# Macaron block (MoE, attention, MoE) on one core: where TensorE issues a pair's scores and V within a step

## What was changed

The scores of pair p move from ahead of V and of the transposes to behind them, directly ahead of Z; V stands between the transposes of head 0 and the middle piece. The lists of the other engines, the waits and the buffers stay as they are.

```diff
                     if valid(nb):
                         take(b, "g", np_, 0 if p + 1 < NPAIR else 1)
                         pe_g(nb, np_, par if p + 1 < NPAIR else 1 - par)
+                    pe_transpose_probs(b, p, 0)
+                    if valid(b):
+                        pe_v(b, par, p)
+                    if p in MIDDLE:
+                        middle(b, par, p)
+                    pe_transpose_probs(b, p, 1)
                     if valid(b):
                         g = at(b, p)
                         pe.wait_ge(qk_ready, g + 1)
...
                                 if c == 1:
                                     ins.then_inc(scores_ps, 1)
-                        pe_v(b, par, p)
-                    pe_transpose_probs(b, p, 0)
-                    if p in MIDDLE:
-                        middle(b, par, p)
-                    pe_transpose_probs(b, p, 1)
                     zb, zp = back(b, p, 3)
                     if valid(zb):
                         g = at(zb, zp)
```

## What the kernel has to compute

```python
# the reference, shortened
def attn(x, w_q, w_k, w_v, w_o):
    q, k, v = (einsum('bsd,hdk->bhsk', x, w) for w in (w_q, w_k, w_v))
    scores = einsum('bhqk,bhmk->bhqm', q, k) / 8
    z = einsum('bhqm,bhmk->bhqk', softmax(scores, -1), v)
    return x + merge_heads(z) @ w_o

x = x + 0.5 * moe_ffn(layernorm(x))      # 4096 tokens, 8 experts, gelu
x = x + attn(layernorm(x))
x = x + 0.5 * moe_ffn(layernorm(x))
```

## Baseline

| | kernel before |
|---|---|
| time of the profiled execution | 822.5 us |
| its span | 820.0 us |
| PE busy | 760.7 us (93%), 5674 matmuls |
| DVE / ACT / POOL busy | 582.7 / 590.3 / 471.6 us |
| mean granted TensorE clock | 0.957 |

### One profiled run, no edit

The page is one execution under the profiler, slowest core; times in us unless marked ns, Lnnn a source line. Parts: engine busy times, 40 slices in busy tenths (PEclk is TensorE's granted clock), DMA queues, the critical chain, the costliest instruction groups (busy, mean ns, idle before and its releaser), DMA issues.

```text
span 820.0 us, 18238 instructions
## 1 busy us (share of the span) xinstructions
PE 760.7 (93%) x5674; PEld 572.6 (70%) x5674; DVE 582.7 (71%) x1700; ACT 590.3 (72%) x1854; POOL 471.6 (58%) x397
## 2 busy tenths in 40 slices
PE   5864979999999999999999999999999999998794
PEld 3833946777777777777777777777777777776384
DVE  6751528568787787878787877877888787857362
ACT  3651318879788888887888888797978888886231
POOL 4773524655656566656565757565666566565243
PEclk8575999999999999999999999999999999999897
DMA  8951510000000000000000000000000000000130
GB/s 237 327 179 57 174 50 6 3 7 2 28 2 26 2 26 0 26 1 23 0 23 8 12 6 10 7 11 8 10 9 7 9 1 9 2 9 1 53 91 26
DMA packets 38051, 30.48 MB, mean 37 GB/s; under 512 B 4539, under 2 KB 34958, under 8 KB 37985
## 3 DMA queue, kind: packets, MB, share of 16 engines
q1 hardware_dynamic: 32448, 23.14, 9.8%
q0 software_dynamic: 4096, 5.94, 2.2%
q10 hardware_dynamic: 1440, 0.69, 0.3%
HBM read 15.41 MB, written 18.97 MB: 42 GB/s over the span
## 4 chain that ended last, share of the span: by engine, by line
PE 54%; issue 16%; POOL 16%; DVE 7%; DMA 3%; ACT 2%; ACTq 1%; POOLq 0%; DVEq 0%; SPq 0%
PE SC L1101 10%; PE Z L1123 9%; PE PT L1021 7%; POOL shared L639 7%; PE PJ L1005 4%; POOL zl L625 4%; POOL disp L353 3%; PE Z L1035 3%; PE PJ L1043 2%; PE PJ L1006 2%; PE PJ L1007 2%; PE PJ L1044 2%; PE PJ L1045 2%; ACT shared L721 1%; PE PJ L414 1%
## 5 line engine op out<-in xcount | busy, mean ns | idle before, releaser
L639 POOL TENSOR_TENSOR shared<-shared,rsum 128x1024 f32<-128x1024 f32 x128 | 243.0, 1898 | 232.3 <-DVE rsum L877 190.9
L721 ACT ACTIVATE shared<-SC,nbias 128x256 f32<-128x256 f32 x512 | 236.9, 473 | 0.0
L868 DVE TENSOR_REDUCE nbias<-SC 128x2 f32<-128x512 f32 x256 | 164.4, 683 | 88.9 <-PE SC L1101 88.9
L1021 PE MATMUL PT<-ident,shared 128*128 128x128 f32 x1024 | 148.0, 274 | 2.6 <-POOL shared L639 2.6
L1101 PE MATMUL SC<-QK 64*128 64x256 f32 x1024 | 145.2, 402 | 0.8 <-ACT shared L721 0.8
L1123 PE MATMUL Z<-X 128*64 128x256 f32 x1024 | 138.8, 392 | 0.2 <-ACT zf L736 0.2
L1021 PEld LDWEIGHTS PT<-ident,shared 128*128 128x128 f32 x1024 | 117.3, 142 | 3.7 <-POOL shared L639 3.7
L721 ACT ACTIVATION_READ_ACCUMULATOR shared<-SC,nbias 128x1 f32 x512 | 105.7, 206 | 0.0
L716 ACT ACTIVATE QK<-PJ 128x512 f32<-128x512 f32 x128 | 76.5, 598 | 39.7 <-PE PJ L1007 39.7
L1101 PEld LDWEIGHTS SC<-QK 64*128 64x128 f32 x1024 | 88.2, 186 | 23.3 <-issue 1.3
L625 POOL TENSOR_TENSOR zl<-zf,zh 128x256 fp32r<-128x256 f32 x128 | 93.5, 731 | 6.8 <-ACT zf L736 6.7
(11 more groups left out here) (175 smaller groups left out, 1557.7 us busy)
## 6 DMA issues: line engine op xcount, KB each, us to landing
disp<-empty SPq DMA_DIRECT2D x8, 516.0 KB, 6.8
wqk<-disp SPq DMA_DIRECT2D x12, 258.0 KB, 2.9
X<-in_x_dram SPq DMA_DIRECT2D x4, 512.0 KB, 6.9
ewo<-in_wo_dram SPq DMA_DIRECT2D x8, 256.0 KB, 8.3
x_dram<-shared SPq DMA_DIRECT2D x4, 512.0 KB, 7.4
X<-in_wi_dram SPq DMA_DIRECT2D x8, 256.0 KB, 5.6
shared<-x_dram SPq DMA_DIRECT2D x16, 128.0 KB, 2.1
out_dram<-r_row SPq DMA_DIRECT2D x16, 128.0 KB, 1.8
```

What stands on the lines that cost most here:

```text
L639: nc.gpsimd.tensor_tensor(v, v, bc(rsum[q][:], SEQ), ALU.mult).then_inc(prob_ready, 1)
L721: ins = nc.scalar.activation(prob[p % 4][:, h, c, :], SC[p % 2][h][:, c * SEQ:(c + 1) * SEQ], ACT.Exp, bias=nbias[p % 4][:, k:k + 1], accu ...
L868: nc.vector.tensor_reduce(nbias[p % 4][:, 2 * h:2 * h + 2], SC[p % 2][h][:].rearrange("p (c k) -> p c k", c=2), AX.X, ALU.max, negate=True ...
L1021: ins = nc.tensor.transpose(PT[h][:, j * SEQ + c * P:j * SEQ + (c + 1) * P], prob[tp % 4][:, h, c, j * P:(j + 1) * P], ident[:])
```

## A guess before measuring

A loop closing within each step bounds the kernel: eight steps 50.8 + 3.1 + 1.8 + 1.0 = 56.7 us per batch against 39.9. Adding 235 us (14 batches) and 22 (first two) to about 822 gave 1078 us, range 1045 to 1115.

## Measured

The kernel now needs 31.9% more time.

The changed kernel takes 1084.5 us (median of 4 runs, 1082.64 to 1088.46) against 822.85 us of the kernel before (4 runs). The ratio is 1.319, 95% interval 1.315 to 1.323. The profiled execution's span is 1081.8 us with a mean granted clock of 0.927.

A forecast was written before the change was run, and what follows sets the result against it.

The forecast's parts named there:

- a loop through three engines: Attention, TensorE, VectorE and GpSimd: scores behind the transposes make a path closing within one step, about 6.35 us.
- plain step: Attention step without extras: 2.8 us transposes to scores, 3.35 us maxima to product, some 0.2 us more; about 6.35 us.
- step 3: Fourth of a batch's eight attention steps, counted from 0: adds 3.1 us output projection and 1.8 us routing to the loop.
- routing: Step 3, between maxima and GpSimd's product: the product also waits for it, put at 1.8 us.
- hand-overs: Between the engines in each attention step: some 0.2 us added to the 2.8 and 3.35 us.
- output projection: TensorE in step 3: lies in the loop too and adds 3.1 us.
- The clock: TensorE: clock stays full in the sum; a drop through the new gaps would lie much further up, above 1,200 us.
- other middle pieces: Middle pieces of a batch besides the output projection and routing: an estimated 1.0 us per batch.
- first two batches: Start of the kernel, ahead of the 14 full batches: some 22 us more in all.

## Review

### Why the prediction was right

**The main cause.** With the scores behind the transposes, the step is no longer set by TensorE's work but by a loop through three engines that closes once a step: transposes of p-1, V, transposes, scores of p+1, VectorE's maxima of p+1, and only behind them its reciprocals of p, GpSimd's product of p, the transposes of p. It takes 5.95 us in a plain step of the changed kernel, where a step took 4.6 us before. The kernel went from 822.9 to 1084.5 us. Moving the scores alone made it 1036.3 us (one run), moving V alone 849.5. With TensorE's changed order kept, and VectorE taking the reciprocals (and step 3's routing) ahead of the maxima, it took 893.0 us, so 191 of the 262 us hung on VectorE's order of two things. The Trainium skill, "TensorE: Matmul & The Clock Gate", section "Architectural detail: the array is 16× 32×32, not 1× 128×128", says that VectorE works its queue strictly in order; these traces agree, since in a plain step of the changed kernel the last exponential ended at 548.77 and the reciprocals of its sums started only at 550.17, at the end of the maxima.

**The sum of the plain step.** The prediction put 2.8 us from the transposes to the end of the scores, 3.35 us from the maxima to the end of the product, and 0.2 us for hand-overs, 6.35 in all. Measured were 2.54, 3.35 and 0.06, 5.95 in all. It added the full durations of matmul groups, but in the trace a group's record runs on beside the next group's (the first transposes last 0.66 us, and V starts after 0.41), and the spans between two starts already hold their hand-overs. So each step was put 0.4 us too long, 3.2 us a batch.

**Step 3.** It was put at 6.35 + 3.1 for the output projection + 1.8 for the routing = 11.25 us; it took 11.11, with 3.4 us for the projection (5.95 instead of 2.54 us from the transposes to the maxima) and 1.7 us for the routing (3.18 instead of 1.46).

**The clock.** The prediction left TensorE's clock full in its sum and put a drop above 1,200 us. In a batch read from the trace, step 3 ends in a wait of 3.27 us for GpSimd's product, and the granted clock of the following 5.1 us is 0.50, that is 1.2 of 2.4 GHz. The transposes, V, middle piece and scores of step 4 took 5.08 us to the start of the maxima (531.78 to 536.86), those of step 5 at the full clock 2.76 (540.26 to 543.02): 2.3 us lost. The next batch lost less there: its step 4 took 7.76 us (588.43 to 596.19), this one's 8.48. Over the fourteen full batches (188.0 to 975.7 us) the mean granted clock is 0.96. TensorE's busy time over the whole kernel grew by 44.9 us with the same 5674 matmuls, and the clock's share lies in that growth; no run isolated it. The Trainium skill, same page, section "What's actually happening", gives the same two levels; this trace agrees. Its section "HAM oscillation — how this bites in real kernels" tells of relapses after waits for DMA; the relapse read here came in a wait for GpSimd's product.

**Why the total still fitted.** The predicted batch was 8 x 6.35 + 3.1 + 1.8 + 1.0 = 56.7 us. The batch read, by its steps' starts (520.67 to 577.32), is 56.65: 8 x 5.95 = 47.6, 5.16 for projection and routing, 2.3 for the clock, 1.6 for the other middle pieces. So 3.2 us too many in the steps met 2.3 us of clock, 0.6 us of middle pieces and 0.3 us of step 3 that were missing. The mean of the fourteen batches is 56.3 us. A second pair of errors also met: these batches took 229 us more than before, where the prediction had 235, and what lies outside them 33 us more (18.7 before the first output projection, 14.4 after the last of these), where it had 22 for the first two batches and nothing for the end. The mechanism was right; that the sum came out within 0.6% (1078, its own terms add up to 1079, against 1084.5 us) is partly luck.

**What the prediction had not seen.** Two more loops close within a step. One goes from the first group of transposes over V, ScalarE's copy of V and head 1's exponentials to the reciprocals; with V alone moved it made a step of 4.75 us and cost 27 us. The other goes from the maxima over VectorE's reads of PJ (the buffer that the middle pieces and the Q/K projection both write) to the next Q/K projection; with those reads ahead of the maxima as well the kernel took 862.3 instead of 893.0 us. A step with the first took 4.75 us, one with the second 5.36 us, both less than 5.95, so the main loop hides them in the changed kernel. With V back ahead of the transposes, too, it took 855.1 us, still 33 us more than before. In the profiled execution 24.6 us of that are more idle time of TensorE, most of it in waits that come once a batch, and 9.1 us more busy time; the cause of both stays open.

**Not the cause.** The main loss does not lie in TensorE's own work: in the kernel with the changed order, and with reciprocals and routing first, TensorE was busy for 759.6 us, against 760.7 before the change.

### What to carry to other kernels

Before moving an instruction on the busiest engine, walk the lists of all engines from its result to the next instruction that it now stands behind, and count in how many steps that path closes. A path of 6 us is free when it has two steps of 4.6 us to close and sets the step when it has one. Add such a path by differences of start times, and read the granted clock behind each new wait: here it fell to half in a wait of 3.27 us, and the sum had left that out.

### What was not expected of the hardware

TensorE waited about a quarter of its time in the changed kernel, and the granted clock was 1.00 in most plain steps with waits of 1.5 us, but 0.50 after a wait of 3.27 us in step 3. A plain stretch (columns: length, busy us of PE, its weight loads, DVE, ACT and POOL, PEclk, DMA share, GB/s), where TensorE is busy for 4.43 of 6.00 us:

```profile
546.00:552.00 6.00, 4.43 (x33) 3.15 (x33) 4.70 (x13) 4.83 (x17) 3.67 (x4) 1.00 0.00 1
```

A long wait is not needed, though. At 616 us of the same kernel the clock fell too, and in the 13.5 us before it no wait was longer than 1.52 us:

```profile
602.40:615.90 13.50, 10.35 (x79) 7.62 (x80) 7.60 (x19) 9.34 (x32) 6.79 (x6) 1.00 0.00 1
616.00:619.50 3.50, 3.50 (x18) 2.16 (x19) 0.46 (x1) 1.60 (x6) 0.00 (x0) 0.51 0.00 0
```

The transposes and scores of that step (start us, us):

```profile
614.78 0.66 PE L1021 MATMUL PT<-ident,shared 128*128 128x128 f32 x4 [1.52 <-POOL shared L639]
...
616.93 2.08 PE L1107 MATMUL SC<-QK 64*128 64x256 f32 x8
```

Why the clock held in one plain step and fell in another, no run here shows.

VectorE's two normalising instructions (L841) took 2.17 us together where GpSimd's product (from 529.80, 1.93 us) ran beside them, and 0.60 us in the kernel with reciprocals and routing first, where they began after the product had ended:

```profile
529.63 2.17 DVE L841 TENSOR_SCALAR shared<-shared,c_mean,c_rs 128x128 f32<-128x128 f32 x2
```

The same in the kernel with reciprocals and routing first:

```profile
444.79 1.89 POOL L639 TENSOR_TENSOR shared<-shared,rsum 128x1024 f32<-128x1024 f32 x1 [4.04 <-DVE r_dest L347]
...
446.85 0.60 DVE L841 TENSOR_SCALAR shared<-shared,c_mean,c_rs 128x128 f32<-128x128 f32 x2
```

VectorE's whole busy time fell from 579.6 to 486.6 us in that kernel with 1700 instructions as before. The product kept its 1.9 us. No run was made to show what the two engines share. In both kernels, the transposes that followed waited for or followed the product, not these two instructions.
